# Transformer block with two expert layers: the first layer's gate products from GpSimd to VectorE, and own places in the order for the first and last two batches

### What is the reference?

```python
x = L0_attn_x                                   # [16, 512, 128]
xn = _layernorm(x)
# layer 0: linear attention with 16 heads, and 2 shared + 16 routed experts, all computed densely
up_s = einsum('th,seh->tse', xt, shared_up)     # 2 shared experts, 64 wide each
shared = einsum('tse,she->th', gelu(up_s), shared_down)
probs = softmax(xt @ router_w.T)                # 16 routed experts
gate = top 4 of probs, else 0
act = gelu(einsum('th,reh->tre', xt, routed_up)) * gate[:, :, None]     # the product the change moves
routed = einsum('tre,rhe->th', act, routed_down)
x = x + cosformer(xn) + shared + routed
xn = _layernorm(x)
# layer 1: causal softmax attention (16 heads of 8, rotary), and one of 8 experts per token
route = softmax(x @ router_w + router_b); y = (silu(a) * g) @ w2[e] for the token's best expert e
x = x + softmax_attention(xn) + y * max_prob
```

### Which lines change?

The function `gated` moves, with the same waits and the same operands, from the GpSimd program to the VectorE program, so that the 128 products of 128x512 float32 are VectorE's. The order of stages is changed throughout: new places in every table, a table for batch 1 of the first part beside that of batch 0, and a table `CLOSING` for the last two batches of the softmax attention. Nothing else of the work, the buffers or the semaphores changes.

```diff
@@ FIRST / SECOND (all of the first part but the first batches)
-    stats0=[-50.1],
-    norm0=[-33.8],
-    xnT0=[-24.3],
-    kvr=[-20.9, -19.3, -18.45, -18.45],
-    up=[-23.05, -22.95, -22, -21.45, -19.85, -10.4, -9.25, -9.15, -4.45],
+    stats0=[-41.65],
+    norm0=[-32.35],
+    xnT0=[-18.35],
+    kvr=[-11.4, -7.7, -7.55, -5.8],
+    up=[-14.75, -14.6, -12.8, -1.95, -1.65, -0.85, -0.7, -0.15, 0.2],
...
-    down=[-3.45, -2.15, -1.4, -0.35, 1.45, 2.3, 3.9, 4.35, 6.3],
-    gated=[-5.55, -5.05, -3.25, -3.2, -1, -0.5, -0.25, 0.2],
-    x1=[7.45],
+    down=[3.2, 5.05, 5.55, 5.8, 8.4, 12.3, 14.65, 16.3, 16.45],
+    gated=[0.65, 3.8, 4.45, 5, 5.05, 5.8, 6.3, 7.7],
+    x1=[16.95],
...
-    rope=[14.45, 22.35],
-    parts=[18.55, 31.2],
+    rope=[20.5, 35.15],
+    parts=[24.55, 39.1],
...
@@ OPENING: one table for batch 0 before, one each for batches 0 and 1 after
-    vout=[-142.85])]
+    vout=[-108.75]), placed(
+    stats0=[-154.2],
...
@@ ATTENTION
-    score=[28.65, 29.35, 29.4, 33.1, 33.8, 35.1, 35.25, 35.7, 36.05, 36.35, 36.65, 38.45, 40.85, 42.6, 44.3, 44.45,
-           45, 45.45, 47.05, 47.4],
+    score=[62.7, 63.8, 65.65, 67.1, 67.3, 68.55, 69.4, 69.7, 69.85, 70.05, 71.55, 74.4, 76.3, 76.65, 76.85, 78.75,
+           79.05, 80.3, 80.7, 80.75],
...
@@
+CLOSING = [placed(
+    score=[73.65, 81, 115.95, 127.6, 147.1, 155.5, 163.2, 173.8, 178.25, 187, 213.2, 220.25, 227.45, 227.8, 228.1,
+           235.2, 248.55, 251.45, 251.95, 256.65],
...
@@ stages()
-    out += [(A0 + S2 * b + at, name, b, i) for b in range(B) for at, name, i in ATTENTION]
+    out += [(A0 + S2 * b + at, name, b, i) for b in range(B)
+            for at, name, i in (CLOSING[b - B] if b >= B - len(CLOSING) else ATTENTION)]
@@ vector_program
+    def gated(b, c):
+        dve.wait_ge(s[f"d_gates{(c - 1) // (NC // 2)}"], 32 * (b + 1))
+        dve.wait_ge(s["up"], b * NC + c + 1)
+        dve.tensor_tensor(m.hid[side_of(b)][:, c, :], m.hid[side_of(b)][:, c, :], m.gates[side_of(b)][:, c - 1, :], ALU.mult).then_inc(s["gated"], 1)
@@ pool_program
-    def gated(b, c):
-        pool.wait_ge(s[f"d_gates{(c - 1) // (NC // 2)}"], 32 * (b + 1))
-        pool.wait_ge(s["up"], b * NC + c + 1)
-        pool.tensor_tensor(m.hid[side_of(b)][:, c, :], m.hid[side_of(b)][:, c, :], m.gates[side_of(b)][:, c - 1, :], ALU.mult).then_inc(s["gated"], 1)
```

More of the change, by code:

```diff
@@ L126 @@
 FIRST = placed(
-    stats0=[-50.1],
-    norm0=[-33.8],
-    xnT0=[-24.3],
-    kvr=[-20.9, -19.3, -18.45, -18.45],
-    up=[-23.05, -22.95, -22, -21.45, -19.85, -10.4, -9.25, -9.15, -4.45],
[L132 to L138, removed]
-SECOND = placed(
-    down=[-3.45, -2.15, -1.4, -0.35, 1.45, 2.3, 3.9, 4.35, 6.3],
-    gated=[-5.55, -5.05, -3.25, -3.2, -1, -0.5, -0.25, 0.2],
-    x1=[7.45],
-    stats1=[8.45],
-    norm1=[12.55],
-    xnT1=[12.6],
-    rope=[14.45, 22.35],
-    parts=[18.55, 31.2],
[L148 to L154, removed]
@@ L156 @@
-OPENING = [placed(
[L157 to L182, removed]
-    vout=[-142.85])]
@@ L184 @@
-ATTENTION = placed(
-    score=[28.65, 29.35, 29.4, 33.1, 33.8, 35.1, 35.25, 35.7, 36.05, 36.35, 36.65, 38.45, 40.85, 42.6, 44.3, 44.45,
-           45, 45.45, 47.05, 47.4],
[L187 to L198, removed]
+    stats0=[-41.65],
@@ new lines @@
+    norm0=[-32.35],
+    xnT0=[-18.35],
+    kvr=[-11.4, -7.7, -7.55, -5.8],
+    up=[-14.75, -14.6, -12.8, -1.95, -1.65, -0.85, -0.7, -0.15, 0.2],
+    q=[-13.7],
+    kv=[-2.95],
+    route0=[-5.45],
+    gate=[-4.25],
+    attn0=[-1.2],
+    gT=[-1.9],
+    at0T=[-0.1])
+SECOND = placed(
+    down=[3.2, 5.05, 5.55, 5.8, 8.4, 12.3, 14.65, 16.3, 16.45],
+    gated=[0.65, 3.8, 4.45, 5, 5.05, 5.8, 6.3, 7.7],
+    x1=[16.95],
+    stats1=[18.15],
+    norm1=[19.15],
+    xnT1=[19.2],
+    rope=[20.5, 35.15],
+    parts=[24.55, 39.1],
+    v=[24.4],
+    logits=[21.45],
+    route1=[21.55],
+    expert=[24.1],
+    ranks=[32.25],
+    sort=[21.1, 21.7, 27, 29.25],
+    vout=[35])
@@ new lines @@
+OPENING = [placed(
+    stats0=[-707.85],
+    norm0=[-534.1],
+    xnT0=[-520.15],
+    kvr=[-520.15, -517.25, -491.9, -461.15],
+    up=[-513.35, -506.95, -497.85, -497, -487.3, -482.4, -475.5, -474.95, -462.55],
+    q=[-429],
+    kv=[-228.4],
+    route0=[-282.85],
+    gate=[-256.05],
+    attn0=[-199.95],
+    gT=[-208],
+    at0T=[-199.9],
+    down=[-199.3, -198.1, -196.05, -194.65, -194.4, -193.7, -192.2, -188.75, -187.05],
+    gated=[-197.2, -191.85, -181.2, -179.45, -175.55, -170.15, -165.4, -141.05],
+    x1=[-114.25],
+    stats1=[-96],
+    norm1=[-92.45],
+    xnT1=[-80.2],
+    rope=[-58.5, -28.15],
+    parts=[-38.6, 2.85],
+    v=[-67.2],
+    logits=[-28],
+    route1=[-12.45],
+    expert=[-7.15],
+    ranks=[-2.95],
+    sort=[-42.9, -19.6, -10, 26.2],
+    vout=[-108.75]), placed(
+    stats0=[-154.2],
+    norm0=[-135.85],
+    xnT0=[-123.2],
+    kvr=[-104.95, -94.8, -82.3, -81.5],
+    up=[-116.95, -112.4, -104, -87.3, -56.3, -54.7, -52.5, -52.35, -30.15],
+    q=[-99.1],
+    kv=[-61.2],
+    route0=[-49.5],
+    gate=[-45.45],
+    attn0=[-39.6],
+    gT=[-38.5],
+    at0T=[-26.6],
+    down=[-11.95, -8.35, 1.15, 4.45, 11.25, 11.35, 14.55, 15, 15.75],
+    gated=[-16.3, -15.9, -15.6, -6.2, -0.15, 6.6, 7.7, 11.5],
+    x1=[17.3],
+    stats1=[17.7],
+    norm1=[19.05],
+    xnT1=[19.1],
+    rope=[19.35, 20.5],
+    parts=[20, 22.5],
+    v=[21.25],
+    logits=[20],
+    route1=[22.55],
+    expert=[25.2],
+    ranks=[32.2],
+    sort=[24.35, 30.25, 33.2, 33.95],
+    vout=[24.65])]
@@ new lines @@
+ATTENTION = placed(
+    score=[62.7, 63.8, 65.65, 67.1, 67.3, 68.55, 69.4, 69.7, 69.85, 70.05, 71.55, 74.4, 76.3, 76.65, 76.85, 78.75,
+           79.05, 80.3, 80.7, 80.75],
+    max=[49.85, 51.05, 51.3, 53.75, 56.25, 58.25, 58.5, 59.75, 60.3, 61.55, 62.2, 63.7, 64.55, 65.4, 66.35, 66.45,
+         67.7, 68.4, 69.35, 69.6],
+    mrows=[57.75, 62.95, 69.2, 74.75],
+    mlow=[58.1, 63.05, 69.25, 74.8],
+    value=[68.75, 69.5, 69.75, 75.55, 77.25, 79.95, 82.05, 83.65],
+    sums=[74.75, 83.45],
+    heads=[77, 84.3],
+    mT=[88.1],
+    out=[96.5],
+    relay=[39.1],
+    vload=[36.45],
+    vst=[45.25])
@@ new lines @@
+CLOSING = [placed(
+    score=[73.65, 81, 115.95, 127.6, 147.1, 155.5, 163.2, 173.8, 178.25, 187, 213.2, 220.25, 227.45, 227.8, 228.1,
+           235.2, 248.55, 251.45, 251.95, 256.65],
+    max=[49.95, 51.5, 53.8, 56.7, 59, 59.4, 62, 63.4, 63.85, 65.5, 66.9, 90.2, 96.3, 101.75, 105.25, 137.4, 137.45,
+         152.65, 155.15, 158.1],
+    mrows=[62.65, 105.55, 156.35, 223.4],
+    mlow=[62.85, 105.6, 156.95, 223.4],
+    value=[124.15, 167.9, 199.15, 212.35, 228.6, 237.8, 254.3, 274.65],
+    sums=[198.55, 272.9],
+    heads=[214.25, 274.8],
+    mT=[277.15],
+    out=[298.3],
+    relay=[44],
+    vload=[32],
+    vst=[57]), placed(
+    score=[237.15, 245.5, 254.65, 255.85, 264.35, 279.5, 283.45, 287.3, 301.9, 317.5, 340.45, 340.55, 347.4, 361.65,
+           364.25, 506.85, 529, 537.4, 563.75, 565.85],
+    max=[152, 158.8, 161.45, 180, 180.2, 202.65, 213.75, 215.4, 215.6, 232.85, 234.8, 242, 253.95, 256.95, 267.45,
+         298.4, 324.7, 357.3, 438.95, 449.3],
+    mrows=[214.85, 268.8, 276.1, 468.45],
+    mlow=[232.2, 273.15, 276.3, 468.5],
+    value=[271.05, 286, 329.7, 347, 441.9, 492.5, 592.35, 651.25],
+    sums=[354.45, 597.25],
+    heads=[450.1, 654.6],
+    mT=[662],
+    out=[671.55],
+    relay=[53.7],
+    vload=[158.6],
+    vst=[220.8])]
@@ L200 @@
 START = placed(
-    fill=[-413.95, -411.95],
-    casts=[-31.1],
-    rest=[-169.85])
+    fill=[-615.9, -560.95],
+    casts=[-82],
+    rest=[-206.2])
 TPB, TB0 = 6, 2
 TILES = placed(
-    tile=[24.25, 24.85, 28.5, 29.3, 35.65, 36.3])
+    tile=[58.65, 60.65, 65.6, 67, 69.95, 71.45])
 END = placed(
[L210 to L216, removed]
+    w1=[70.55],
@@ L219, in tile @@
+    w2=[92.4],
+    tables=[65.8, 73, 74.9, 75.15, 75.7, 79.25],
+    pads=[64.1],
+    load=[84.6, 86.7, 89.65, 90.65, 90.75, 100.05],
+    add=[422.9, 448.25, 449.7, 452.3, 475.9, 565.1, 569.15, 620.05, 630.1, 630.4, 670.95, 719.85, 751.15, 771.85,
+         911.7, 916.7])
 def tile(n):
@@ L322 @@
     "casts norm0 norm1 xnT0 up q vs krelu gT at0T e0 yT xh high vcopy vst e1 mrow exp oT mT xsT staged tanh ycopy "
-    "mean0 mean1 kvr kv px gate at0 x1 xl logits rope low onehot base slots mlow sub0 sub1 "
+    "mean0 mean1 gated kvr kv px gate at0 x1 xl logits rope low onehot base slots mlow sub0 sub1 "
     "max heads x2 tables rowzero silu glu chain "
-    "fills kept var0 var1 less0 less1 rstd0 rstd1 shift0 shift1 qs gated rotated rows "
+    "fills kept var0 var1 less0 less1 rstd0 rstd1 shift0 shift1 qs rotated rows "
     "d_x d_nextx d_big d_w d_wup d_wq d_wrest d_restx d_gate d_gates0 d_gates1 d_relayq d_relayk d_relayed d_vout d_vload d_sorted d_mrows0 d_mrows1 d_w1 d_w2 d_pad d_out"
@@ L1202, in outputs @@
         dve.tensor_scalar(m.ysb[:, u, :], wk(("outputs", 0, n))[:, 0:D], m.xsb[:, u, D + 1:D + 2], None, ALU.mult).then_inc(s["ycopy"], 1)
```

(4 more changed lines are left out.)

### Where does the old version spend its time?

The page is one execution under the profiler, slowest core; times in us unless marked ns, Lnnn a source line. Parts: engine busy times, 40 slices in busy tenths (PEclk is TensorE's granted clock), DMA queues, the critical chain, the costliest instruction groups (busy, mean ns, idle before and its releaser), DMA issues.

```text
span 1429.1 us, 28905 instructions
## 1 busy us (share of the span) xinstructions
PE 1216.2 (85%) x9951; PEld 696.5 (49%) x9951; DVE 944.6 (66%) x2055; ACT 848.6 (59%) x1351; POOL 665.3 (47%) x1016
## 2 busy tenths in 40 slices
PE   5578788888898888877699999999999999998775
PEld 2244444444444443432256666666666666664332
DVE  2235766766666775676767777777777777776561
ACT  4256566556666665433466666666766666665444
POOL 2446747646676666433233333333433433343354
PEclk9789989989999998876699999999999999999787
DMA  4533334333343333534241232132032203320354
GB/s 130 141 88 84 79 92 103 86 90 93 96 110 94 94 93 79 129 71 158 53 107 27 54 55 38 35 55 52 24 53 55 51 26 56 54 38 17 55 60 45
DMA packets 86496, 104.48 MB, mean 73 GB/s; under 512 B 12215, under 2 KB 61239, under 8 KB 86089
## 3 DMA queue, kind: packets, MB, share of 16 engines
q1 hardware_dynamic: 73584, 89.97, 27.8%
q0 software_dynamic: 12768, 12.66, 4.8%
HBM read 73.09 MB, written 28.91 MB: 71 GB/s over the span
## 4 chain that ended last, share of the span: by engine, by line
PE 60%; DVE 16%; issue 8%; ACT 7%; POOL 5%; DMA 2%; SPq 1%; ACTq 0%; DVEq 0%; POOLq 0%
PE PS L677 10%; PE PS L710 9%; PE PS L560 7%; PE PS L721 5%; PE PS L662 5%; PE PS L644 5%; PE PS L512 3%; PE PS L491 3%; DVE nm L1104 2%; ACT flow L865 2%; PE PS L504 2%; ACT xn L743 2%; PE PS L628 2%; DMA qk<-mrows 2%; PE PS L576 1%
## 5 line engine op out<-in xcount | busy, mean ns | idle before, releaser
L865 ACT ACTIVATE flow<-PS 128x1024 f32<-128x1024 f32 x320 | 323.0, 1021 | 164.1 <-PE PS L662 157.6
L1263 POOL TENSOR_SCALAR_AFFINE_SELECT flow<-flow 128x256 f32<-128x256 f32 (+1 forms) x448 | 193.4, 446 | 431.3 <-ACT flow L865 428.4
L677 PE MATMUL PS<-flow 128*32 128x512 f32 (+3 forms) x2048 | 184.2, 482 | 3.2 <-POOL flow L1263 1.5
L1104 DVE TENSOR_REDUCE nm<-PS 128x2 f32<-128x1024 f32 x128 | 156.2, 1221 | 36.2 <-PE PS L628 35.6
L1106 DVE TENSOR_REDUCE nm<-PS 128x2 f32<-128x768 f32 x128 | 122.3, 956 | 78.8 <-PE PS L628 74.6
L644 PE MATMUL PS<-qk 34*128 34x512 f16 (+3 forms) x1024 | 129.7, 316 | 39.3 <-DVE nm L1104 17.8
L512 PE MATMUL PS<-xnT,up 128*128 128x512 f32 x288 | 152.3, 640 | 8.0 <-ACT early L770 2.5
L662 PE MATMUL PS<-qk 34*128 34x512 f16 (+3 forms) x1024 | 127.7, 318 | 30.2 <-DVE nm L1110 10.4
L710 PE MATMUL PS<-xsT,w1s 128*128 128x128 f32 x1136 | 140.6, 277 | 0.0
L710 PEld LDWEIGHTS PS<-xsT,w1s 128*128 128x128 f32 x1136 | 134.8, 194 | 0.8
L560 PE MATMUL PS<-early,down 128*128 128x512 f32 x162 | 91.5, 665 | 8.4 <-POOL early L1250 8.4
(11 more groups left out here) (183 smaller groups left out, 2263.6 us busy)
## 6 DMA issues: line engine op xcount, KB each, us to landing
early<-gate_rows SPq DMA_DIRECT2D x36, 512.0 KB, 7.9
qk<-gate_rows SPq DMA_DIRECT2D x28, 512.0 KB, 7.9
qk<-relay_q SPq DMA_DIRECT2D x64, 128.0 KB
qk<-relay_k SPq DMA_DIRECT2D x64, 128.0 KB
xsb<-xs SPq DMA_DIRECT2D x71, 65.0 KB, 1.8
values<-vtmp SPq DMA_DIRECT2D x16, 256.0 KB
relay_k<-qkh SPq DMA_DIRECT2D x32, 128.0 KB, 8.8
vld<-values SPq DMA_DIRECT2D x16, 256.0 KB, 2.6
```

What stands on the lines that cost most here:

```text
L677: ins = pe.matmul(m.PS[32 * j:32 * j + 32, m.PV, kt * P:], m.vst[b % 2][:, kt, 4 * g + j, :], m.pt[:, r, k * L + o:k * L + o + L - kt * P] ...
L865: act.activation(m.pt[:, n % RING, :], m.PS[:, i:i + 2, :].rearrange("p k c -> p (k c)"), ACT.Exp, scale=1.0 / SCALE).then_inc(s["exp"], 1)
L1104: dve.tensor_reduce(nm[:, :, n, 3], ps, AX_X, ALU.max, negate=True).then_inc(s["max"], 1)
L1263: ins = pool.affine_select(part, part, [[0, part.shape[1]], [1, P]], ALU.is_ge, nothing, base=0, channel_multiplier=-1)
```

### How fast was the old version?

| what | us |
|---|---|
| median of 3 runs (lowest, highest) | 1442.21 (1427.19, 1469.74) |
| the profiled execution's own time | 1430.85 |
| span of its trace | 1429.1 |
| TensorE busy | 1216.2 (85%) |
| VectorE busy | 944.6 (66%) |
| ScalarE busy | 848.6 (59%) |
| GpSimd busy | 665.3 (47%) |

### What did the forecast say?

The prediction took TensorE as the fullest but not full engine, waiting on VectorE's small operations and GpSimd. From the profiled 1431 us, 30 us of saved waits and 5 us at the two ends gave 1396 us, range 1362 to 1430.

### Faster or slower?

New time over old: 0.9546, so faster.

The kernel after takes 1371.36 us (median of 4 runs, 1369.73 to 1374.21), the kernel before 1441.68 us (median of 4 runs). The ratio of the two is 0.9546, with a 95% interval of 0.9474 to 0.9619: faster by 4.5%. The profiled execution of after spans 1372.4 us, that of before 1429.1 us, 56.7 us more.

The account below looks back on a forecast made before the run.

Parts of the forecast that it names:

- VectorE is held up while GpSimd multiplies: First layer: VectorE's small SBUF operations wait for GpSimd's products; one-hot write 179 ns at best, 1297 ns at the median.
- The move adds 88 us to VectorE and gives 80 back: VectorE, first layer: 0.69 us more per product, 88 us; five small operations a batch regain about 1 us each, 80 us.
- 30 us of the 71 us that TensorE waits for the one-hot, the norm's output and the products are saved: First layer: TensorE waits 24.6 us for the one-hot, 38.5 for the norm's output, 8.4 for the products; 30 us saved.
- The new places at the two ends may bring 5 us: New order at the kernel's two ends: perhaps 5 us gained; last 129 us have 34 us of TensorE idle.
- Less overlap at the changeover between the two layers: Softmax attention starts about one batch later in order than first layer ends: about 1455 us; slower by over 2%: 0.09.

### Why was the prediction right?

The main cause of the outcome: the first layer ends 61 us earlier (its last residual addition starts at 559.1 us instead of 620.5), and in about equal parts because VectorE no longer stands still behind GpSimd's products, which shortens TensorE's idle time, and because with the new order TensorE runs its first layer almost wholly at full clock. Moving the products alone brought the end of the first layer to 603.0 us and the kernel to 0.984 of its time; the new order alone, with the products still on GpSimd, to 590.4 us and 0.986; both to 559.1 us and 0.955. (These times of the first layer are from single profiled runs; the one with the products moved alone was the longest of its four.)

The two effects can be told apart in the time from the first to the last residual addition of the first layer. The last column is an estimate: in stretches of 2 us, TensorE's busy time multiplied by the share of the clock that was missing.

| kernel | us | idle | busy | clock | busy time lost to the lower clock |
|---|---|---|---|---|---|
| before | 566.7 | 94.8 | 471.9 | 0.92 | 38 |
| products moved alone | 547.2 | 65.9 | 481.4 | 0.89 | 53 |
| order alone | 534.6 | 88.9 | 445.7 | 0.97 | 11 |
| after | 504.5 | 63.3 | 441.2 | 0.97 | 10 |

The move takes 29 us of idle time from the first layer in the old order and 26 us in the new one. The order takes 26 us of matmul time with the products on GpSimd and 40 us with them on VectorE, nearly all of it time at the lower clock; the 40 us is at the upper end, as it uses the longest run. From before to after it is 31.5 us of idle time and 30.7 us of matmul time.

The forecast was 1396 us (1362 to 1430) and the kernel took 1371.36 us: inside the range, 25 us below its middle. Its sum had 35 us of gain where the traces differ by 56.7. What it lacked is the clock, which stood in none of its terms. Two other effects that it left out of the sum, 13.5 us gained in the steady softmax attention and 16.8 us lost at the changeover, nearly cancel, and that is luck.

- **VectorE is held up while GpSimd multiplies.** Right, and shown. With 128 useless 128x512 products on GpSimd beside the kernel after, VectorE's products went from 0.69 to 1.52 us and the first layer ended 89 us later. With GpSimd held for 1.03 us each time by a power of 128x4 elements instead, VectorE kept its 0.68 us and the first layer ended only 3 us later; with affine selects of 1.26 us, as long as a product, it ended 44 us later and VectorE's products took 0.88 us. So it is mostly GpSimd's access to SBUF, not its queue; only the "whenever both have operands in SBUF" of the prediction is too wide, as the power has its operands there too. The Trainium skill, page "SBUF — State Buffer", section "SBUF: two separate sides", says that a VectorE instruction with two SBUF inputs and a GpSimd instruction that reads SBUF take turns at a shared pair of ports, and that the one who starts first keeps it for its whole instruction. The one-hot writes of 1.30 us beside products of 1.27 us agree with that; the 128x4 power, which reads SBUF too, took 1.03 us and held nobody up, does not, and the measurement decides.
- **The move adds 88 us to VectorE and gives 80 back.** Right: its products took 84.0 us (47.0 + 37.0), and its busy time over the kernel went from 944.6 to 945.4 us, so 83 us came back. Five small operations of a batch, which write 128x32 or 128x64 elements, gave back 4.8 us of it by their medians, 76 us in 16 batches. VectorE was busy 73 to 74 us of 100 from 200 to 500 us, inside the 70 to 75 that were forecast. GpSimd was put at about 35 and was at 39 to 42.
- **30 us of the 71 us that TensorE waits for the one-hot, the norm's output and the products are saved.** Right in size: the three went from 71.5 to 44.3 us, and all idle time of the first layer fell by 31.5 us. It is less clean than it looks. The one-hot's 24.6 us are gone, and the products' own wait did not shrink (8.4 to 9.9 us), but two other waits grew: for the copy of the first layer's result from 1.5 to 12.9 us, and for the masked key-value product from 3.3 to 10.5 us. The wait for the one-hot also fell to 0.3 us with the order alone, where the write still took 1.30 us; there TensorE waited 27.0 us for VectorE's bias additions instead. That the move removes idle time is shown by the move alone: the one-hot's wait fell to 1.3 us and the idle time of the first layer from 94.8 to 65.9 us.
- **The new places at the two ends may bring 5 us.** This is the term that was mis-sized. The order's places were taken as a matter of the two ends. Alone they bring 30 us in the middle of the first layer, most of it through the clock, and some 13.5 us in the steady part of the softmax attention (the expert tiles took 559 us from first to last in all five kernels measured with the new order, 571 to 573 us in the three with the old). There the clock was 1.00 in both, and TensorE was busy 97.4 us of 100 where it had been busy 94.8. At the two ends they bring nothing that shows: the first residual addition starts at 54.6 us, before at 53.8, and from the last expert tile to the end it is 130.5 us, before 129.1. What the own table of the last two batches does by itself was not run.
- **Less overlap at the changeover between the two layers**, the strongest way to a slower kernel, was real: from the end of the first layer to the first attention output it takes 119 to 122 us in each of the five kernels with the new order, 103 to 105 us in the three with the old. It gave back 17 us. The prediction had put the kernel at 1455 us if this came true; the loss was smaller, and the gains of the first layer and of the steady part outweighed it.

Why the order changes the clock: in the old order two waits of a batch lie close together, 1.8 us for the second layer norm's output and 0.7 us for the copy of its transpose, with small matmuls between; with the products moved, TensorE was busy 1.66 us of 4 there and then ran some 7 us at half clock, and the batch before it shows the same half-clock stretch. Filling these two waits with useless matmuls brought the clock of 300 to 400 us from 0.90 to 1.00 and the end of the first layer from 603.0 to 574.5 us; by the times of all runs the gain is nearer 22 us. In the kernel after the waits of a batch lie apart. The one for the norm's output is shorter (1.18 us) and followed within 0.5 us by matmuls of 128x512, and from 200 us on the clock is 1.00 without filling:

```profile
306.90 0.63 PE L549 MATMUL PS<-kc,yT 128*128 128x128 f32 x4 [0.87 <-ACT yT L868]
...
310.04 1.12 PE L570 MATMUL PS<-xnT,up 128*128 128x512 f32 x2 [0.75 <-DVE kvm L1027]
...
315.17 0.66 PE L549 MATMUL PS<-kc,xn 128*128 128x128 f32 x4 [1.18 <-ACT xn L801]
315.66 1.88 PE L570 MATMUL PS<-xnT,up 128*128 128x512 f32 x4
```

The new order does not do it by itself: with the products still on GpSimd the clock from 200 to 500 us was 0.98, with a half-clock stretch from 315 to 318 us right behind a wait of 2.1 us for VectorE. That filling the old gap restores the clock is shown; that the new order does it by the same means is read from this timeline, and no run changed only these places. The clock also explains why the move alone gained so little: it took 29 us of idle time from the first layer, but matmul time rose by 9.5 us, as more of it ran at half clock. Whether the two parts together are worth more than their product is open, as the intervals just touch.

The Trainium skill, page "TensorE: Matmul & The Clock Gate", section "HAM oscillation — how this bites in real kernels", tells of a kernel where a wait in each tile makes the next one start at the slow clock. The traces here agree, with granted clocks of 0.50 right behind the gap.

### What carries over to other kernels?

Before work is kept on GpSimd because it is free, look at the shortest and the median duration of VectorE's SBUF-to-SBUF operations: here a 128x32 operation had 179 ns at best and 1297 ns at the median, so VectorE was paying for GpSimd's work, and taking that work over cost VectorE nothing. When TensorE limits, read its granted clock in stretches of 2 us beside its busy time: between 300 and 400 us the kernel with the products moved alone had less idle time (7 of 100, clock 0.90) than the kernel after (10 of 100, clock 1.00), and it was the slower one. A new order of stages has to be judged in every part of the kernel, since it can gain in the middle and give back at the seam.

### What did the runs show of the hardware that was not expected?

- A GpSimd operation does not hold VectorE up for its busy time as such. By the medians, VectorE's 128x512 product takes 0.69 us in the kernel after, 0.68 us beside 128x4 powers of 1.03 us, 0.88 us beside affine selects of 0.86 and 0.40 us, and 1.52 us beside 128x512 products of 1.28 us.
- It works both ways, where the two meet: with VectorE doing the gate products, GpSimd's rotary addition took 1429 ns on average in the kernel after and 1271 ns with the order alone, but 1267 ns in the kernel with the gaps filled, where VectorE does them too.
- Useless matmuls can pay: with them TensorE was busy 33.1 us of each batch (95.6% of 34.7 us), in the kernel after 30.2 us, so they are about 3 us a batch. Still they made the kernel 1.6% faster, by the clock.
